# Transformer layer on one core: value weighing in one session per image, bias products moved by a slot, SBUF buffers at multiples of 64 bytes

## What was changed

It does four things:

1. `weigh_values` runs for all four chunks of an image at once: at n = 2 for image 1 of the group before, at n = 6 for image 0 of this one. Slots 0 and 4 have none. `pT` gets four buffers, and the copy into one waits for the weighing of four slots before.
2. `bias_products` moves from the end of slot 0 to the end of slot 1, after the values of image 0; it waits until these were copied out of `ps_c`. `add_row` moves from slot 1 to slot 2.
3. The wait for `row_ready` moves from the first `values` of the opening group to the next user of `ps_c`: the flip of x for image 0 of group 1 (which stands in slot 2), and for image 1 of group 17 (slot 2 of group 16).
4. `sb` rounds each tensor up to 64 bytes, so that all buffers start at a multiple of 64.

```diff
         def sb(name, shape, dt=F32, where=top):
-            return where.enter_context(nc.sbuf_tensor(name, shape, dt))
+
+            each = 64 // mybir.dt.size(dt)
+            room = -(-math.prod(shape[1:]) // each) * each
+            place = where.enter_context(nc.sbuf_tensor(name, [shape[0], room], dt))
+            whole = place[:, 0:math.prod(shape[1:])]
...
-            pT = buf("pT", [P, 2, HQ, P])
+            pT = buf("pT", [P, KC, HQ, P])
...
-                                                    pT[:, n % 2, j], start=True, stop=True)
+                                                    pT[:, n % KC, j], start=True, stop=True)
...
                             if b == 0 and opens(g):
-                                pe.wait_ge(row_ready, 1 + crosses(g))
                                 wait_split(pe, crosses(g), WV)
...
                     def flip_x(g, b):
                         pe.wait_ge(s["xn_done"], at(g * GB + b + 1))
+                        if opens(g - 1) and (b == 1 or not crosses(g)):
+                            pe.wait_ge(row_ready, 1 + crosses(g - 1))
...
-                        if n % 2 == 0 and (cur if n >= 4 else prev):
-                            weigh_values(*lag(g, n, 4))
-                            weigh_values(*lag(g, n, 3))
+                        if n == 2 and prev or n == 6 and cur:
+                            for k in range(KC):
+                                weigh_values(*lag(g, n, 6 - k))
...
-                        if n == 0 and opens(g):
+                        if n == 1 and opens(g):
                             bias_products(g)
...
-                        pe.wait_ge(s["k_copied"], (g + 1) * KC)
+                        pe.wait_ge(s["v_copied"], g * GB + 1)
                         pe.wait_ge(raw_in[st % 2][WO], arrived(st))
                         pe.wait_ge(cv_ready, st + 1)
...
-                        if n >= 2 or known(g, 1):
-                            act.wait_ge(s["pv_done"], at(slot_no(*lag(g, n, 2))))
-                        nc.scalar.copy(pT[:, n % 2], ps_t[:]).then_inc(s["pT_copied"], 1)
+                        if n >= KC or known(g, 1):
+                            act.wait_ge(s["pv_done"], at(slot_no(*lag(g, n, KC))))
+                        nc.scalar.copy(pT[:, n % KC], ps_t[:]).then_inc(s["pT_copied"], 1)
...
-                        if n == 1 and opens(g):
+                        if n == 2 and opens(g):
                             add_row(int(crosses(g)))
```

More of the change, by code:

```diff
@@ L88, in sb @@
         def sb(name, shape, dt=F32, where=top):
-            return where.enter_context(nc.sbuf_tensor(name, shape, dt))
+            each = 64 // mybir.dt.size(dt)
+            room = -(-math.prod(shape[1:]) // each) * each
+            place = where.enter_context(nc.sbuf_tensor(name, [shape[0], room], dt))
+            whole = place[:, 0:math.prod(shape[1:])]
+            axes = " ".join(f"d{i}" for i in range(1, len(shape)))
+            if len(shape) == 2:
+                return whole
+            return whole.rearrange(f"p ({axes}) -> p {axes}", **{f"d{i}": shape[i] for i in range(2, len(shape))})
         def ps(name, shape, dt=F32, where=top):
```

## The program it belongs to

```python
q, k, v = split(layernorm(x, ln1_s, ln1_b) @ w_qkv + b_qkv)
x = x + merge(softmax(mask(q @ k.T / sqrt(32))) @ v) @ w_ao + b_ao
q = layernorm(x, ln2_s, ln2_b) @ w_q + b_q
k, v = split(ctx @ w_kv + b_kv)
x = x + merge(softmax(mask(q @ k.T / sqrt(32))) @ v) @ w_co + b_co
x = x + gelu(layernorm(x, ln3_s, ln3_b) @ w1 + b1) @ w2 + b2
```

## The kernel as it stood

| | |
|---|---|
| median of 3 runs | 1857.26 us (1856.85 to 1859.74) |
| the profiled execution, own time | 1858.18 us |
| its span in the profile | 1856.2 us |
| attention / MLP, by the timeline | about 1172 us / 684 us |
| mean granted TensorE clock | 0.988 |
| granted TensorE clock, 37 to 43 us / 592 to 596 us | 0.50 (1.2 GHz) / 1.00 (2.4 GHz) |

### One profiled run, no edit

One profiled execution on the slowest core, in us unless ns is written; L12 is line 12 of the kernel. 1 busy time (PEld: TensorE's weight loads), 2 busy tenths in 40 slices (PEclk: granted clock), 3 DMA queues, 4 the chain that ended last, 5 costly groups with the idle time before them and its releaser, 6 DMA issues. The chain is left out here.

```text
span 1856.2 us, 40418 instructions
## 1 busy us (share of the span) xinstructions
PE 1774.4 (96%) x13328; PEld 1236.5 (67%) x13328; DVE 1021.2 (55%) x3467; ACT 1013.1 (55%) x3138; POOL 551.4 (30%) x698
## 2 busy tenths in 40 slices
PE   5999999999998999999999996899999999999999
PEld 4788888888876788888888874444444444444444
DVE  4676666766676776676676775544232323333221
ACT  3776667766775677776676765543233232323232
POOL 3443443443443344344343343011020202010110
PEclk9999999999999999999999998999999999999999
DMA  6121111111232432122121123302011010101010
GB/s 202 63 78 51 48 48 51 54 57 48 61 119 92 132 113 75 58 65 79 59 70 64 59 73 117 103 1 69 14 54 57 11 57 11 57 11 68 0 46 23
DMA packets 76000, 116.67 MB, mean 63 GB/s; under 512 B 13216, under 2 KB 21536, under 8 KB 75936
## 3 DMA queue, kind: packets, MB, share of 16 engines
q1 hardware_dynamic: 75936, 115.86, 19.8%
HBM read 90.66 MB, written 25.17 MB: 62 GB/s over the span
## 5 line engine op out<-in xcount | busy, mean ns | idle before, releaser
L1065 POOL TENSOR_TENSOR a_p_s<-a_p_s,a_rcp 128x512 f32<-128x512 f32 x256 | 267.2, 1044 | 654.6 <-DVE a_rcp L837 654.6
L725 ACT ACTIVATE a_p_s<-a_t_s,a_mx 128x128 f32<-128x128 f32 x1024 | 398.7, 395 | 4.1 <-DVE a_mx L828 4.1
L1230 PE MATMUL m_ps_y<-m_down,m_g_r 128*128 128x512 f16 x1536 | 353.2, 379 | 0.0
L1216 PE MATMUL m_ps_h<-mlp_xT,up 128*128 128x512 f16 x1536 | 349.8, 379 | 1.6 <-PEq L404 1.6
L1310 DVE SCALAR_TENSOR_TENSOR m_g_r<-m_g_t,up_by,m_g_r 128x512 f16<-128x512 f32 x128 | 102.2, 798 | 414.7 <-ACT m_g_r L1288 414.6
L1216 PEld LDWEIGHTS m_ps_h<-mlp_xT,up 128*128 128x128 f16 x1536 | 150.2, 98 | 181.5 <-issue 2.1
L1230 PEld LDWEIGHTS m_ps_y<-m_down,m_g_r 128*128 128x128 f16 x1536 | 150.2, 98 | 176.7 <-issue 0.4
L818 DVE TENSOR_TENSOR a_ps_s<-a_ps_s,a_m_mul 128x512 f32<-128x512 f32 x256 | 176.8, 691 | 118.1 <-POOL a_m_add L1060 59.6
L828 DVE CUSTOM_DVE_ANT_0 a_t_s<-a_ps_s,a_m_add 128x128 f32<-128x128 f32 x1024 | 230.8, 281 | 6.2 <-DVE a_ps_s L818 6.1
L1271 ACT ACTIVATE m_g_t<-m_ps_h,bias_cols,back 128x512 f32<-128x512 f32 x128 | 99.4, 776 | 229.3 <-PE m_ps_h L1216 229.3
L573 PE MATMUL a_ps_q<-wt,a_cT 128*128 128x512 f32 x768 | 216.9, 419 | 5.3 <-ACT a_v_t L746 3.9
(11 more groups left out here) (94 smaller groups left out, 2276.3 us busy)
## 6 DMA issues: line engine op xcount, KB each, us to landing
a_x_t<-in_x SPq DMA_DIRECT2D x32, 256.0 KB, 2.7
a_res_t<-in_x SPq DMA_DIRECT2D x32, 256.0 KB, 2.8
x_after_self<-a_y_t SPq DMA_DIRECT2D x32, 256.0 KB, 2.1
a_w_stage<-in_w SPq DMA_DIRECT2D x32, 256.0 KB, 2.8
a_x_t<-x_after_self SPq DMA_DIRECT2D x32, 256.0 KB, 2.7
a_enc_t<-in_ctx SPq DMA_DIRECT2D x32, 256.0 KB, 3.4
a_res_t<-x_after_self SPq DMA_DIRECT2D x32, 256.0 KB, 2.7
raw_wt<-in_w SPq DMA_DIRECT2D x32, 256.0 KB, 4.1
```

Of the source, the lines that this page charges most:

```text
L725: last = nc.scalar.activation(p_s[:, n % 2, j], t_s[:, n % 2, j], ACT.Exp, scale=-1.0, bias=mx[:, n % 2, j:j + 1], accum_out=sums[:, n % 2 ...
L1065: nc.gpsimd.tensor_tensor(p_s[:, n % 2], p_s[:, n % 2], rcp[:, n % 2].unsqueeze(2).to_broadcast([P, HQ, P]), ALU.mult).then_inc(s["normal" ...
L1216: last = nc.tensor.matmul(ps_h[j % 2][:], w1[hw][:, j // KC, kc, (j % KC) * P:(j % KC + 1) * P], xT[:, hx, kc], start=(k == 0), stop=(k == ...
L1230: last = nc.tensor.matmul(ps_y[b][:], g_r[:, j % 2, hg, b * P:(b + 1) * P], w2[hw][:, j // KC, j % KC], start=(j == 0 and x == 0), stop=(j ...
```

## A guess before measuring

TensorE, busy 96% of the span, was taken as the bound. Merges 19.8 plus bias products 4.0 and 0.5 made 24.3 us off the profiled 1858.18, so 1833.9, or 1833 on the median's scale; range 1828 to 1846.

## Measured

New time over old: 0.988, so faster.

The changed kernel takes 1835.26 us (median; 1833.05 to 1839.72) beside 1857.05 for the kernel before: a ratio of 0.988, 95% interval 0.9868 to 0.9893, or 21.8 us less. The forecast was 1833, with a range of 1828 to 1846. The profiled execution is the longest of the four: 1839.72 us, with a span of 1837.7 against 1856.2.

The account below looks back on a forecast made before the run.

Parts of the forecast that it names:

- The forecast case: Whole kernel: TensorE stays the bound and its list gets shorter; 1828 to 1839 us, chance 0.68.
- The sum: Whole kernel: merges 19.8, bias products 4.0 in group 0 and 0.5 in group 16, together 24.3 us.
- the merge: Weighing sessions on TensorE, two per group merged: 0.33 us each, 60 paying merges, 19.8 us.
- Where merges don't pay: Slots 4 and 6 of group 16, group 0's opening, the tail behind group 31: 60 of 64 merges pay.
- The chain just in time: VectorE and GpSimd, slots 4 to 7, up to slot 5's transposition: length unchanged, value 0, bounds -0.43 and +1.3 us.
- norm instructions above 1.30 and 1.65: VectorE's first two norm instructions beside GpSimd: taking longer than 1.30 and 1.65 us would show the prediction wrong.
- the rivals of 1842 and 1869 us: VectorE's chain slips: only slots 0 and 2 merges pay, chance 0.18; or a residual delays it, 0.54 us lost per group, 0.04.
- Bias products, group 0: Values go first at 34.1, products follow, then second values at once: gain taken as 4.0 us.
- the middle value: Group 0's bias products: 4.0 us taken between gains of 5.0 at full clock and 2.4 at half.
- Bias products, group 16: Values take the products' place, VectorE's idle time before `add_row` goes away: gain 0.5 us, bounds 0 and 1.5.
- Alignment: All buffers at multiples of 64 bytes: costed at nothing; rival that it matters to fp32r, 1785 to 1815 us, chance 0.05.

Follow-up runs that it names:

- the move alone: The kernel before with only `bias_products` moved to slot 1, `add_row` to slot 2, and the waits belonging to them: 1852.4 us, ratio 0.997.
- the merge alone: The kernel before with only the weighing merged and four `pT` buffers; bias products and buffer addresses as before: 1840.59 us, ratio 0.9899.
- the flip first: Changed kernel, slot 4's output row before the scaling, and self-attention slot 3's flip of x for image 1 before the outputs: 1828.18 us, ratio 0.9837.

## Afterwards

### Why the prediction was right, point by point

**The forecast case is what happened**: sessions of x32 at 1.01 us, TensorE the bound, TensorE's list shorter by most of what was taken out. 1833 was forecast, 1835.26 measured. The sum was 24.3 us; the profiles differ by 18.5, the medians by 21.8. So the sum was too large, mostly by one term, and the clock, which the forecast did not count, gave part of it back.

**The mis-sized term is the merge, in slot 4.** The prediction took 0.33 us for both merges of a group, since "slots 4 and 5 differ by the session alone", and expected slot 4 "as long as slot 5". The first merge gives 0.33 to 0.37 (0.26 to 0.29 in cross-attention), near the 0.31 to 0.33 worked out. The second gives 0.13 to 0.21: slot 4 takes 3.10 us, because the session had covered the output row that the queries wait for. The prediction followed the chains that end at the transposition and at the scores and missed the one that ends at slot 4's first query. It should have asked of each wait behind the removed session how long it had been over: `y_done` was 0.66 us old, against 0.77 us of session taken away. A group is 0.52 us shorter (0.46 in cross-attention) instead of the 0.66 forecast. The 57 halves in groups 1 to 15 and 17 to 31 outside the places named next come to 13.9 us instead of 57 x 0.33 = 18.8.

**Where merges don't pay.** Four were set aside for group 16 and the two ends. Slots 4 to 7 of groups 14 and 17, limited by VectorE's chain, were missed, and so was slots 0 to 3 of group 15. TensorE there waits for GpSimd at the transposition that group 14 left over, timeline of PE before and after:

```profile
550.08 0.66 PE L540 MATMUL a_ps_t<-ident,a_p_s 128*128 128x128 f32 x4 [0.68 <-POOL a_p_s L1065]
```

```profile
541.75 0.66 PE L548 MATMUL a_ps_t<-ident,a_p_s 128*128 128x128 f32 x4 [1.45 <-POOL a_p_s L1074]
```

The wait grew by 0.77 us, more than that half saved, and the half became 0.40 longer. Slots 4 to 7 of group 30, also counted as paying, are 0.52 longer. For group 16 the prediction erred the other way: its slots 4 to 7 are 0.73 us shorter, and the wait of 3.07 us behind them is 2.40.

**The chain just in time** did what was worked out. GpSimd's product ends at 333.52 and the transposition comes 0.14 us later; the scores wait 0.30 us for the query copy as before (0.31). The chain from scaling to inversion got 0.18 us shorter, against a value of 0 with bounds of -0.43 and +1.3. GpSimd's product of slot 4 now takes 1.51 us instead of 1.04, beside a VectorE instruction of 0.74 that came first, and the two behind that take 1.41 and 1.77 beside GpSimd, where 1.30 and 1.65 did before. As their mean over the kernel those products went from 1044 to 1094 ns. The Trainium skill ("SBUF — State Buffer", "SBUF: two separate sides") says that of a VectorE instruction with two SBUF inputs and a GpSimd one that reads SBUF, the one that starts first gets the shared ports for its whole length and the other is blocked. The lengths above agree with that in kind: 1.51 us instead of 1.04 for the one that came second. The prediction named norm instructions above 1.30 and 1.65 as a sign of being wrong, and 1.77 is such a sign. It didn't mean what it was meant to show: the three together take 3.92 us instead of 3.69, but the gap of 0.43 us before the inversion closed as well, so the end of the chain did not move back. In the steady groups the rivals of 1842 and 1869 us fall with it. The loss that the first of them describes did come in slots 4 to 7, about half of it, by slot 4's queries; and its mechanism is at work in groups 14 and 17.

**Bias products, group 0.** The timeline of PE in the changed kernel:

```profile
35.34 3.02 PE L581 MATMUL a_ps_c<-wt,a_xT 128*128 128x512 f32 x12
40.24 5.40 PE L712 MATMUL a_ps_c<-raw_wt,a_cv 128*128 128x512 f32 x8 [1.88 <-ACT a_v_t L755]
45.07 1.97 PE L581 MATMUL a_ps_q<-wt,a_xT 128*128 128x512 f32 x6
...
54.84 2.70 PE L569 MATMUL a_ps_c<-a_xT,wt 128*128 128x256 f32 x12 [2.26 <-DVE a_xT L858]
```

The order is the forecast one: values first, 1.88 us of idle time for their copy (2.2 forecast), products, second values at once. The products take 5.40, between the 3.67 and the 6.26 of the earlier trace rows. With the move alone the same eight take 3.70 behind the same 1.88 us. So both clocks that the prediction weighed occur, and the middle value fits the one profile by luck: slots 0 to 3 are 3.67 us shorter here, 5.34 with the move alone, and 4.0 was forecast. Slots 4 to 7 are 1.27 us longer, where the twelve key matmuls behind 2.26 us of idle time take 2.70 us instead of 1.68. The prediction didn't look at what comes behind. But this isn't shown to be the change's doing: with the merge alone the idle time is as before (2.10 us) and the clock is down all the same, and with the flip first it is 2.27 us and the clock stays up (table in "Each part alone").

**Bias products, group 16**: 0.5 forecast, with bounds 0 and 1.5; 1.19 with the move alone, by the route described (the transposition at 584.17 waits 0.55 us, products 3.60). VectorE's idle time before `add_row` doesn't go away, as the prediction had it, but moves behind slot 1's inversion: it is 3.89 us in the changed kernel, ahead of slot 2's scaling. The other 2.3 us in slots 0 to 3 of group 16, which the forecast has not, are the clock.

**Alignment**: 0 forecast, 0.9995 measured.

In sum, the profiles differ by 5.8 us less than forecast. The 57 halves fell short by 4.9, the three other halves taken as paying by 1.9, and group 0 by 1.6; 1.3 more were lost before the first scores and behind the last ones, for which I have no cause; and group 16 gave 3.9 more than forecast, 2.3 of it clock. On the median, executions with a higher mean clock than the profiled one add some more. That the forecast came out within 2.3 us of the median is partly luck: these errors partly cancel.

### What to carry to other kernels

- A run of narrow matmuls among wide ones is paid twice, going in and coming out; here about 0.33 us per session in self-attention, found both by halving the sessions and by doubling them. Gather them as far as the buffers allow.
- When work is taken out from between two instructions of the bound engine, list all waits of the instruction behind it and how long each had been over. One that is younger than the work removed becomes the new limit; an engine in order can often run its producer earlier at no cost.
- Where TensorE idles for two to three us, look at the granted clock of the stretch behind it before you credit a time to the change. Here one such stretch is worth 2.3 us either way, in a comparison of 18 to 22, and one trace of each kernel doesn't tell whether the change or the execution decides it.

### What was unexpected of the hardware

- Behind idle time of the same length TensorE runs at either clock: after 2.38 us it was granted 1.2 GHz (scores 2.09 us) and after 2.40 to 2.43 us in the same place 2.4 GHz (1.17 us); after 3.07 us at the start of group 17 the scores took 1.97 us in the kernel before and 1.17 with the move alone. So the length of the idle time alone doesn't decide it.
- A shift of 4 bytes makes slot 5 of fp32r matmuls 3.01 us instead of 2.93, while the step from multiples of 32 to 64 bytes changes nothing (ratio 0.9995).
- The wait of 0.15 us in slot 4 shows in no view of waits; it shows only as distances between matmuls, 155 and 225 ns in place of 117 and 118.
